# A cross-network tower on one core: low parts and products joined, group sums folded inside the loop, x stores moved to ScalarE

## Chip, cores and metric

One core of a Trainium2 chip runs the whole kernel. The metric is the device time of one execution in microseconds (us), the median of several runs. One further execution is recorded by the hardware profiler; every row below is from that one.

## What is computed

For 1024 samples, 32 embeddings of 64 numbers are looked up, sent through two layers of a compressed interaction network, and the result through a small dense tower:

```python
e = stack([tbl_f[ids[:, f]] for f in range(32)], axis=1)          # 1024 x 32 x 64
def cin_layer(h, x0, W, b):
    z = einsum('bhd,bmd->bhmd', h, x0).reshape(b, H * 32, d)
    return relu(einsum('bcd,oc->bod', z, W) + b)
out0 = cin_layer(e, e, W0, b0)                                    # 128 rows
direct1 = cin_layer(out0[:, :64], e, W1, b1)                      # 128 rows
z = sum(concat([out0[:, 64:], direct1], axis=1), axis=-1)         # over d: 1024 x 192
h = relu(concat([z, dense_ctx]) @ W_top1 + b_top1)
h = relu(h @ W_top2 + b_top2)
y = h @ W_top3
```

## The kernel before

The samples form G = 8 groups of 128. A block is four of the 64 dimensions d of one group: N = 512 columns. There are BPG = 16 blocks in a group and T = 128 in all, and every engine runs its own written-out list of work, block by block, held together by semaphores.

Features of a block. GpSimd gathers the embeddings of a group by 32 indirect DMAs (`gather`), spread over the blocks of the group before. ScalarE collects a block's columns (`stage_block`), TensorE turns them (`turn_features`), ScalarE copies them (`copy_x`), and SP stores them twice in a scratch tensor in DRAM, in one of four slots (`store_x`). SP loads them back from there in nine shifted arrangements, in the five parts of `LOADS`, into `feat` (two buffers by parity), and for two blocks at a time into `far_x` (`load_far`). All of SP's DMAs go out in the order of its list.

Layer 0 of block t+1 is worked on during step t. VectorE multiplies (`products0`, two instructions of two K tiles each), TensorE sums them in `out0` (`layer0`), and a last matmul, `layer0_far` (L673), adds what is left over from `far_stack`; it completes `out0`. I call it the far matmul. ScalarE then makes the hidden rows, `relu0` (L428, for pairs 0 to 3) and, a step later, `relu0_swapped` (for pairs 4 to 7).

Layer 1 has eight pairs of K tiles. VectorE writes each pair's product (`product1`). Seven pairs are split in a high and a low part, so that they can run as fast matmuls: ScalarE rounds the high part (`round_pair`, L412), and the low part is the difference, by GpSimd for pairs 0, 2, 3, 5 and 6 (`low_part`, L307, one instruction of 128 x 1024 each) and by VectorE for pairs 1 and 4. TensorE multiplies by the high part (`by_high`, L682 and L684) and by the low part (`by_low`, L691). Pair 7 isn't split (`plain`, L698). Semaphores `high_ready` and `low_by_pool` count in the order of the pairs, `split_used` frees the buffers for the next block. Sums over the blocks of each group are kept in `acc0` and `acc1` (`pool0`, `pool1`), one stretch of 512 columns for each group; `fold` (L573) sums the four d of all groups at the end, in two halves, and the tower follows.

The order on three engines is written out. TensorE, in step t: by_high 0, layer0 (t+1, pair 0), by_low 0, by_high 1, turn_features (t+4), layer0 (t+1, pair 1), layer0_far (t+1), by_low 1, then by_high and by_low of 2, 3, 4 and 5 in turn, plain, by_high 6, by_low 6. GpSimd: in odd blocks the far product for t+1 and t+2, low 0, in odd blocks the far low part, then low 2, 3, 5, 6, with one gather in an odd block and three in an even one between them. ScalarE, from the middle of step t:

```python
                round_pair(t, 4)
                if not (known(t) and t >= T - 4):
                    copy_x(t + 4, par)
                round_pair(t, 5)
                if not (known(t) and t == T - 1):
                    relu0(t + 1)
                round_pair(t, 6)
                if not (known(t) and t >= T - 2):
                    copy_base(t + 2, par)
```

VectorE, in step t: pairs 0 and 1, products0 (t+1, 0), pair 2, products0 (t+1, 1), low 1, pair 3, pool1 (t-1), pairs 4, 5, 6, low 4, pair 7, pool0 (t+1).

Of the kernel before, what the change touches and what calls it, by code (L numbers as in the profile page):

```python
# [6 lines left out]
def cin_tower_program(nc, ids, ident, w0_fwd, w0_rev, w0_far, w1, w1_plain, b1, dense, wt1a, wt1b, bt1, wt2, bt2,  # L7
# [7 lines left out]
    P = 128  # L15
# [36 lines left out]
    with ExitStack() as ctx:  # L52
# [36 lines left out]
        acc0 = sb("acc0", [P, G * N])  # L89
        acc1 = sb("acc1", [P, G * N])  # L90
# [5 lines left out]
        emb_flat = emb[:, :, :, :].rearrange("p f a d -> p (f a d)")  # L96
        top_a = emb_flat[:, 0:B]
        top_b = emb_flat[:, B:2 * B]
        wt1a_sb = emb_flat[:, 2 * B:2 * B + J1 * P]
        wt1b_sb = emb_flat[:, 2 * B + J1 * P:2 * B + 2 * J1 * P]  # L100
        wt2_sb = emb_flat[:, 2 * B + 2 * J1 * P:2 * B + (2 + J2) * J1 * P].rearrange("p (i j) -> p i j", j=J2 * P)
        wt2_flat = wt2_sb.rearrange("p i j -> p (i j)")
# [6 lines left out]
        wt2_high = w1_high[:, :, :, :].rearrange("p s t m -> p (s t m)")[:, 0:J1 * J2 * P]  # L109
        wt2_low = w1_low[:, :, :, :].rearrange("p s t m -> p (s t m)")[:, 0:J1 * J2 * P]  # L110
# [27 lines left out]
        acc_cleared = sem("acc_cleared")  # L138
        acc_biased = sem("acc_biased")
        top_loaded = sem("top_loaded")  # L140
        staged = sem("staged")
# [70 lines left out]
        def _(sp):  # L212
# [33 lines left out]
            def load_far(slot):  # L246

                for half in range(2):
                    src = bass.AP(scratch, (2 * slot * F + half * Q // 2) * N,
                                  [[2 * F * N, 2], [N, Q // 2], [1, N]])  # L250
# [12 lines left out]

            def step(t, s):

# [12 lines left out]
                if not (known(t) and t >= T - 4):  # L278
                    store_x(t + 4, s)
# [12 lines left out]
            sp.wait_ge(staged, T)  # L292
            sp.dma_start(top_a[0:HID, :], dense).then_inc(top_loaded, 16)
            sp.dma_start(wt1a_sb, wt1a).then_inc(top_loaded, 16)
            sp.dma_start(wt1b_sb, wt1b).then_inc(top_loaded, 16)
            sp.dma_start(wt2_sb, wt2).then_inc(top_loaded, 16)
# [5 lines left out]
        def _(pool):  # L302
            def low_part(t, i):
                j = SPLIT.index(i)
                wait(pool, high_ready, NSP * t + j + 1)
                wait(pool, split_used, NSP * (t - 1) + j + 1)
                nc.gpsimd.tensor_tensor(low[:, j, :, :], full[:, BY_POOL.index(i), :, :],  # L307
                                        high[:, j, :, :].bitcast(fp32), op=ALU.subtract).then_inc(low_by_pool, 1)
# [29 lines left out]
            def group(g, par):  # L338
                for c in range(BPG):
# [8 lines left out]
                    for n, i in enumerate(BY_POOL):  # L348
                        if more and c == AHEAD and n == 2:
# [4 lines left out]
                        low_part(t, i)  # L354
# [27 lines left out]
        def _(act):  # L382
# [108 lines left out]
            for t in range(T - 6, T):  # L491
                step(t, t % 2)
# [355 lines left out]
```

## Time and profile before

| | |
|---|---|
| time, median of 3 runs | 2093.15 us (2093.04 to 2093.45) |
| the profiled execution | 2093.69 us, its span 2091.9 us |
| mean granted clock of TensorE in it | 0.996 |
| PE, PEld, DVE, ACT, POOL busy | 96%, 65%, 94%, 75%, 92% of the span |

PE is TensorE's matmuls, PEld its weight loads, DVE VectorE, ACT ScalarE, POOL GpSimd, SP the engine that issues DMAs (SPq its list). A timeline row gives start and length in us, the engine, the line, the operation, what it writes and reads, shapes, and how many instructions the row joins ("x2"); in brackets the idle time ahead of it and what ended that. A matmul's end is modelled, and neighbours overlap. A window row gives the window, its length, and the busy time of PE, PEld, DVE, ACT and POOL with their instructions, then the granted clock as a share of full speed, the share of the DMA engines in use and GB/s.

### The profile page before, as it was taken

To read this page: it belongs to the slowest core of one execution; us is meant where nothing else is said; L and a number is where in the kernel's file an instruction comes from. 1 tells how busy PE (TensorE), PEld (TensorE's weight loads), DVE (VectorE), ACT (ScalarE), POOL (GpSimd) and SP (SyncE) were. 2 spreads that over 40 slices of the span, in tenths; PEclk is the share of its full clock that TensorE was granted. 3 is DMA by queue.
4 is the path that set the end of the run, shared out by engine and by line. 5 is a ranking of instruction groups with operands and counts; after the bars stand their busy time and mean duration, and the time that the engine had idled before them with its cause. 6 is when DMAs were issued, how large, how long until landed. Compare 5 with 4: busy or idle time off the path is not lost.

```text
span 2091.9 us, 33730 instructions
## 1 busy us (share of the span) xinstructions
PE 2003.9 (96%) x7256; PEld 1350.5 (65%) x7256; DVE 1968.2 (94%) x1818; ACT 1577.4 (75%) x2274; POOL 1932.4 (92%) x1036
## 2 busy tenths in 40 slices
PE   0399999999999999999999999999999999999999
PEld 0266666666666666666666666666666666666665
DVE  2399999999999999999999999999999999999996
ACT  1388778778777777877877877777787787778874
POOL 7399999999999999999999999999999999888882
PEclk9899999999999999999999999999999999999999
DMA  2577767777676676776767767677676776766660
GB/s 64 139 174 172 178 157 179 167 171 177 158 179 169 168 178 157 180 170 167 173 163 177 173 164 177 162 174 177 159 178 164 172 177 157 178 158 171 170 161 1
DMA packets 235824, 339.43 MB, mean 162 GB/s; under 512 B 46063, under 2 KB 79215, under 8 KB 235666
## 3 DMA queue, kind: packets, MB, share of 16 engines
q1 hardware_dynamic: 227602, 330.74, 64.5%
q0 software_dynamic: 8192, 8.40, 2.3%
q14 instruction: 26, 0.21, 0.0%
q8 instruction: 4, 0.07, 0.0%
HBM read 322.18 MB, written 16.78 MB: 162 GB/s over the span
## 4 chain that ended last, share of the span: by engine, by line
PE 82%; POOL 7%; issue 4%; DVE 3%; ACT 1%; DMA 1%; SPq 1%; DVEq 0%; ACTq 0%; POOLq 0%
PE out L667 18%; PE out L691 18%; PE out L682 17%; PE out L684 17%; PE out L698 9%; POOL low L307 3%; POOL emb L311 3%; PE out L673 1%; DVE full L540 1%; SPq L244 1%; ACT high L412 1%; DVE prod L525 1%; PE base L658 1%; DVE emb L573 1%; DVE full_ps L543 0%
## 5 line engine op out<-in xcount | busy, mean ns | idle before, releaser
L307 POOL TENSOR_TENSOR low<-full,high 128x1024 fp32r<-128x1024 f32 x640 | 1523.4, 2396 | 44.7 <-ACT high L412 36.6
L540 DVE TENSOR_TENSOR full<-hid,feat 128x1024 f32<-128x1024 f32 x640 | 768.0, 1217 | 6.3 <-ACT hid L428 1.8
L682 PE MATMUL out<-high,w_high 128*128 128x512 f32 x1792 | 761.7, 425 | 4.2 <-ACT high L412 4.2
L412 ACT ACTIVATE high<-full 128x1024 fp32r<-128x1024 f32 x640 | 664.9, 1048 | 115.6 <-DVE full L540 112.8
L684 PE MATMUL out<-high,w_low 128*128 128x512 f32 x1792 | 708.9, 396 | 0.0
L691 PE MATMUL out<-low,w_high 128*128 128x512 f32 x1792 | 619.7, 427 | 1.9 <-POOL low L307 1.8
L667 PE MATMUL out<-prod,w_sb 128*128 128x512 f32 x1024 | 484.3, 596 | 16.3 <-DVE prod L525 16.3
L691 PEld LDWEIGHTS out<-low,w_high 128*128 128x128 f32 x1792 | 334.2, 189 | 170.9 <-issue 60.1
L682 PEld LDWEIGHTS out<-high,w_high 128*128 128x128 f32 x1792 | 338.1, 189 | 111.2 <-issue 18.0
L684 PEld LDWEIGHTS out<-high,w_low 128*128 128x128 f32 x1792 | 337.3, 188 | 105.2 <-issue 30.6
L525 DVE TENSOR_TENSOR prod<-base,feat 128x1024 f32<-128x1024 f32 x256 | 310.9, 1215 | 52.2 <-ACT base L405 52.2
L550 DVE TENSOR_TENSOR low<-full_ps,high 128x1024 fp32r<-128x1024 f32 x256 | 311.7, 1218 | 24.4 <-ACT high L412 24.3
L543 DVE TENSOR_TENSOR full_ps<-hid,feat 128x1024 f32<-128x1024 f32 x256 | 313.0, 1223 | 0.0
L412 ACT ACTIVATE high<-full_ps 128x1024 fp32r<-128x1024 f32 x256 | 258.5, 1010 | 53.2 <-DVE full_ps L543 53.2
L435 ACT ACTIVATE hid<-out 32x512 f32<-32x512 f32 x512 | 288.0, 562 | 9.3
L667 PEld LDWEIGHTS out<-prod,w_sb 128*128 128x128 f32 x1024 | 185.9, 191 | 164.2 <-issue 141.2
L311 POOL DMA_INDIRECT emb<-in_tbl_dram,ids_now x224 | 217.1, 969 | 36.7 <-issue 26.2
L698 PE MATMUL out<-prod,w_plain_sb 128*128 128x512 f32 x512 | 240.6, 592 | 0.0
L421 ACT ACTIVATE far_stack<-far 32x512 fp32r<-32x512 f32 x192 | 120.8, 629 | 118.3 <-POOL far L319 116.8
L428 ACT ACTIVATE hid<-out 64x512 f32<-64x512 f32 x256 | 145.5, 568 | 47.3 <-PE out L673 45.8
L536 DVE TENSOR_TENSOR prod<-hid,feat 128x1024 f32<-128x1024 f32 x128 | 155.4, 1214 | 0.0
L698 PEld LDWEIGHTS out<-prod,w_plain_sb 128*128 128x128 f32 x512 | 97.0, 189 | 72.5 <-issue 61.2
(79 smaller groups left out, 825.5 us busy)
## 6 DMA issues: line engine op xcount, KB each, us to landing
feat<-features_by_row SPq DMA_DIRECT2D x2304, 128.0 KB, 3.1
features_by_row<-turned_x SPq DMA_DIRECT2D x256, 64.0 KB
far_x<-features_by_row SPq DMA_DIRECT2D x128, 64.0 KB
emb<-in_tbl_dram,ids_now POOLq DMA_INDIRECT x224
full<-in_w_dram SPq DMA_DIRECT2D x1, 1024.0 KB, 7.2
emb<-in_tbl_dram,ids_sb POOLq DMA_INDIRECT x32
emb<-in_wt_dram SPq DMA_DIRECT2D x1, 512.0 KB, 5.8
w_sb<-in_w_fwd_dram SPq DMA_DIRECT2D x1, 256.0 KB
```

The lines of the kernel that those rows point to most:

```text
L307: nc.gpsimd.tensor_tensor(low[:, j, :, :], full[:, BY_POOL.index(i), :, :], high[:, j, :, :].bitcast(fp32), op=ALU.subtract).then_inc(low_ ...
L412: nc.scalar.activation(high[:, j, :, :], src, ACT.Copy).then_inc(high_ready, 1)
L435: last = nc.scalar.activation(hid[1][Q * q:Q * q + Q, :], out0[Q * h:Q * h + Q, :], ACT.Relu)
L525: nc.vector.tensor_tensor(prod0[:, pair, :, :], twice(base[:, :]), feat[:, par, 1 + 2 * pair:3 + 2 * pair, :], op=ALU.mult)\
L540: nc.vector.tensor_tensor(full[:, n, :, :], hidden, partners, op=ALU.mult).then_inc(full_ready, 1)
L543: nc.vector.tensor_tensor(full_ps[:, :, :], hidden, partners, op=ALU.mult)\
L550: nc.vector.tensor_tensor(low[:, j, :, :], full_ps[:, :, :], high[:, j, :, :].bitcast(fp32), op=ALU.subtract).then_inc(low_by_dve, 1)
L667: last = nc.tensor.matmul(out0[:, :], w0_sb[:, 2 * pair + half, :], prod0[:, pair, half, :], start=(pair == 0 and half == 0), stop=False)
L682: nc.tensor.matmul(out1[par][:, :], w1_high[:, j, half, :], high[:, j, half, :], start=(i == 0 and half == 0), stop=False)
L684: nc.tensor.matmul(out1[par][:, :], w1_low[:, j, half, :], high[:, j, half, :], start=False, stop=False)
L691: mm = nc.tensor.matmul(out1[par][:, :], w1_high[:, j, half, :], low[:, j, half, :], start=False, stop=last and half == 1)
L698: mm = nc.tensor.matmul(out1[par][:, :], w1_plain_sb[:, half, :], prod1[:, half, :], start=False, stop=False)
```

## The change

It touches five things.

- Low parts: GpSimd's pairs 2 and 3, and its pairs 5 and 6, are one instruction each, over 128 x 2048. It waits for both high parts and adds two to `low_by_pool` at its end. Gathers keep their number per block.
- Products: `products0` is one instruction of four K tiles, and pairs 2 and 3, and 5 and 6, of layer 1 are one instruction each (`two_products1`).
- Group sums: `acc0` and `acc1` hold one group. The first block of a group writes them afresh, and `fold0` and `fold1` sum the four d of a group inside the loop, in its last block and in the first block of the next. The clearing and biasing of `acc` at the start go. The top weights get tiles of their own and are loaded at the start.
- x stores: ScalarE issues them, behind `round_pair(t, 5)` and ahead of `relu0(t + 1)`.
- Start: SP loads parts 0 and 1 of block 0 once x of block 0 is stored, then `far_x`, then the rest of block 0 and block 1. VectorE's setup waits for `ones_set`, which GpSimd sets behind its first 32 gathers. The far rows are interleaved otherwise in `far_x` and its weights.

TensorE's order of work in the loop is as it was. The core of the diff:

```diff
-            def store_x(t, slot):
-                wait(sp, x_copied, t + 1)
-                for copy in range(2):
-                    dst = bass.AP(scratch, (2 * slot + copy) * F * N, [[P, P], [1, P]])
-                    sp.dma_start(dst, turned_x[:, slot % 2, :]).then_inc(x_stored, 16)
...
+            def store_x(t, slot):
+
+                wait(act, x_copied, t + 1)
+                wait(act, x_stored, 32 * t)
+                for copy in range(2):
+                    dst = bass.AP(scratch, (2 * slot + copy) * F * N, [[P, P], [1, P]])
+                    nc.scalar.dma_start(dst, turned_x[:, slot % 2, :]).then_inc(x_stored, 16)
...
-            for t in range(2):
-                store_x(t, t)
-                sp.wait_ge(x_stored, 32 * (t + 1))
-                for part in range(len(LOADS)):
-                    load_features(t, part)
+            sp.wait_ge(x_stored, 32)
+            load_features(0, 0)
+            load_features(0, 1)
+            sp.wait_ge(x_stored, 64)
             load_far(0)
-            store_x(2, 2)
-            sp.wait_ge(x_stored, 96)
-            store_x(3, 3)
+            for part in range(2, len(LOADS)):
+                load_features(0, part)
+            for part in range(len(LOADS)):
+                load_features(1, part)
...
-            def low_part(t, i):
-                j = SPLIT.index(i)
-                wait(pool, high_ready, NSP * t + j + 1)
-                wait(pool, split_used, NSP * (t - 1) + j + 1)
-                nc.gpsimd.tensor_tensor(low[:, j, :, :], full[:, BY_POOL.index(i), :, :],
-                                        high[:, j, :, :].bitcast(fp32), op=ALU.subtract).then_inc(low_by_pool, 1)
+            def low_part(t, pairs):
+                j, n, k = SPLIT.index(pairs[0]), BY_POOL.index(pairs[0]), len(pairs)
+                wait(pool, high_ready, NSP * t + j + k)
+                wait(pool, split_used, NSP * (t - 1) + j + k)
+                nc.gpsimd.tensor_tensor(low[:, j:j + k, :, :], full[:, n:n + k, :, :],
+                                        high[:, j:j + k, :, :].bitcast(fp32), op=ALU.subtract)\
+                    .then_inc(low_by_pool, k)
...
-                    for n, i in enumerate(BY_POOL):
-                        if more and c == AHEAD and n == 2:
+                    for n, pairs in enumerate(((0,), (2, 3), (5, 6))):
+                        if more and c == AHEAD and n == 1:
...
-                        if todo and (n == 2 if c % 2 else n in (0, 2, 3)):
+                        if todo and (n == 1 or c % 2 == 0):
...
             stage_block(0, 0)
             stage_block(1, 1)
             copy_x(0, 0)
+            store_x(0, 0)
             copy_x(1, 1)
+            store_x(1, 1)
             stage_block(2, 0)
             stage_block(3, 1)
-            copy_x(2, 0)
-            copy_x(3, 1)
+            copy_x(2, 2)
+            store_x(2, 2)
+            act.wait_ge(w0_summed, 2)
+            nc.scalar.activation(w0_stack[:, :, :], w0_far_sb[:, 0, :, :], ACT.Copy).then_inc(w0_stack_rounded, 1)
+            copy_x(3, 3)
+            copy_base(0, 0)
+            store_x(3, 3)
             stage_block(4, 0)
-            copy_base(0, 0)
             round_far(0)
...
                 round_pair(t, 5)
+                if not (known(t) and t >= T - 4):
+                    store_x(t + 4, s)
                 if not (known(t) and t == T - 1):
                     relu0(t + 1)
                 round_pair(t, 6)
...
+            def products0(t, par):
+                wait(dve, base_ready, t + 1)
+                for pair in range(2):
+                    wait_features(dve, part_of(2 * pair), t, par)
+                wait(dve, prod0_used, Z0 // 2 * t)
+                nc.vector.tensor_tensor(prod0[:, :, :, :].rearrange("p i a n -> p (i a) n"), four_times(base[:, :]),
+                                        feat[:, par, 1:1 + Z0, :], op=ALU.mult).then_inc(prod0_ready, 2)
+
+            def two_products1(t, par, i):
+                way, k, _ = PAIRS[i]
+                n = BY_POOL.index(i)
+                wait(dve, hid1_ready if way else hid0_ready, t + 1)
+                wait_features(dve, part_of(k), t, par)
+                wait_features(dve, part_of(k + 2), t, par)
+                wait(dve, low_by_pool, NPOOL * (t - 1) + n + 2)
+                nc.vector.tensor_tensor(full[:, n:n + 2, :, :].rearrange("p i a n -> p (i a) n"),
+                                        four_times(hid[way][:, :]), feat[:, par, 1 + k:5 + k, :], op=ALU.mult)\
+                    .then_inc(full_ready, 2)
...
+            def fold0(g):
+                wait(dve, pooled0, BPG * (g + 1))
+                nc.vector.tensor_reduce(top_a[HID:P, bass.ds(g * P, P)], over_dimensions(acc0, slice(HID, P)),
+                                        axis=AX.X, op=ALU.add).then_inc(folded0, 1)
...
-            nc.vector.memset(acc1[:, :], 0.0).then_inc(acc_cleared, 1)
-            nc.vector.memset(acc0[:, :], 0.0).then_inc(acc_cleared, 1)
+            dve.wait_ge(ones_set, 1)
             dve.wait_ge(w0_loaded, 48)
...
                 product1(t, par, 0)
+                if c == BPG - 1:
+                    fold0(g)
                 product1(t, par, 1)
                 if more:
-                    products0(t + 1, 1 - par, 0)
-                product1(t, par, 2)
-                if more:
-                    products0(t + 1, 1 - par, 1)
+                    products0(t + 1, 1 - par)
                 low_part(t, 1)
-                product1(t, par, 3)
+                two_products1(t, par, 2)
                 if not (known(t) and t == 0):
-                    pool1(t - 1, 1 - par)
+                    pool1(t - 1, 1 - par, g if c == 1 else None)
                 product1(t, par, 4)
-                product1(t, par, 5)
-                product1(t, par, 6)
+                if c == 0 and not (known(t) and t == 0):
+                    fold1(g - 1)
+                two_products1(t, par, 5)
                 low_part(t, 4)
                 product1(t, par, 7)
```

## Rows read from the trace of the kernel before

**Rows 1.** The page, part 1: busy us, share of the span, instructions of each engine.
```profile
PE 2003.9 (96%) x7256; PEld 1350.5 (65%) x7256; DVE 1968.2 (94%) x1818; ACT 1577.4 (75%) x2274; POOL 1932.4 (92%) x1036
```

**Rows 2.** Windows: a group that gathers, then the last 15 blocks.
```profile
1070.00:1316.70 246.70, 246.36 (x899) 166.55 (x897) 241.87 (x225) 194.56 (x281) 240.85 (x130) 1.00 0.71 170
1809.20:2038.50 229.30, 229.30 (x840) 156.51 (x838) 226.79 (x211) 181.44 (x255) 197.85 (x91) 1.00 0.67 168
```

**Rows 3.** Timeline of PE: start, length, line, tiles, count; idle before and its releaser.
```profile
87.04 0.80 PE L673 MATMUL out<-far_stack,w_stack 98*128 98x512 f32 x1 [11.04 <-POOL far_stack L323]
...
99.04 0.80 PE L673 MATMUL out<-far_stack,w_stack 98*128 98x512 f32 x1
...
1137.91 0.73 PE L691 MATMUL out<-low,w_high 128*128 128x512 f32 x2
...
1147.09 0.80 PE L673 MATMUL out<-far_stack,w_stack 98*128 98x512 f32 x1
...
1153.32 0.63 PE L691 MATMUL out<-low,w_high 128*128 128x512 f32 x2
...
1161.06 1.88 PE L667 MATMUL out<-prod,w_sb 128*128 128x512 f32 x4
1162.38 0.80 PE L673 MATMUL out<-far_stack,w_stack 98*128 98x512 f32 x1
...
2038.48 0.80 PE L673 MATMUL out<-far_stack,w_stack 98*128 98x512 f32 x1
```

**Rows 4.** Timeline of ACT in the same block and the next.
```profile
1146.53 1.05 ACT L412 ACTIVATE high<-full 128x1024 fp32r<-128x1024 f32 x1
1147.92 1.15 ACT L428 ACTIVATE hid<-out 64x512 f32<-64x512 f32 x2 [0.34 <-PE out L673]
1148.99 1.05 ACT L412 ACTIVATE high<-full 128x1024 fp32r<-128x1024 f32 x1
...
1156.79 1.91 ACT L421 ACTIVATE far_stack<-far 32x512 fp32r<-32x512 f32 x3 [1.89 <-POOL far L319]
```

**Rows 5.** Timeline of POOL in the same stretch.
```profile
1152.14 0.96 POOL L311 DMA_INDIRECT emb<-in_tbl_dram,ids_now  x1 [0.16 <-issue]
...
1155.45 1.30 POOL L319 TENSOR_TENSOR far<-far_x 32x512 f32<-32x512 f32 x1
1156.70 2.39 POOL L307 TENSOR_TENSOR low<-full,high 128x1024 fp32r<-128x1024 f32 x1
1159.05 1.29 POOL L323 TENSOR_TENSOR far_stack<-far,far_stack 32x512 fp32r<-32x512 f32 x1
1160.30 4.75 POOL L307 TENSOR_TENSOR low<-full,high 128x1024 fp32r<-128x1024 f32 x2
```

**Rows 6.** Timeline of the prologue: POOL's gathers, DVE's clearing, the first matmuls.
```profile
5.94 3.47 DVE L577 MEMSET acc<- 128x4096 f32 x1 [0.80 <-issue]
7.07 3.71 POOL L311 DMA_INDIRECT emb<-in_tbl_dram,ids_sb  x1 [0.31 <-issue]
...
13.69 2.84 POOL L311 DMA_INDIRECT emb<-in_tbl_dram,ids_sb  x1 [0.30 <-issue]
14.06 2.35 DVE L594 TENSOR_SCALAR acc<-acc,b_sum 128x4096 f32<-128x4096 f32 x1
...
70.01 5.99 PE L667 MATMUL out<-prod,w_sb 128*128 128x512 f32 x8 [16.33 <-DVE prod L525]
```

**Rows 7.** Timeline of SP's list in the prologue.
```profile
50.49 0.81 SPq L230 DMA_DIRECT2D features_by_row<-turned_x  x2
52.74 1.16 SPq L237 DMA_DIRECT2D feat<-features_by_row  x2
...
67.25 1.09 SPq L237 DMA_DIRECT2D feat<-features_by_row  x2
```

**Rows 8.** Timeline of the end: folds on DVE, and PE behind them.
```profile
2063.28 7.50 DVE L573 TENSOR_REDUCE emb<-acc 128x512 f32<-128x2048 f32 x2
...
2067.17 1.96 PE L752 MATMUL full_ps<-emb 128*128 128x512 f32 x4 [0.27 <-DVE emb L573]
```

More of the change, by code:

```diff
@@ L291, in _ @@
             step(T - 3, 1)
[L292 to L296, printed above, removed]
             sp.wait_ge(top_act, 2 * J1 + 2 * J2 + 2)
@@ L484, in step @@
                     copy_base(t + 2, par)
-            step(0, 0)
-            step(1, 1)
-            with act.Fori(1, T // 2 - 3) as pair:
-                step(pair * 2, 0)
-                step(pair * 2 + 1, 1)
-            for t in range(T - 6, T):
-                step(t, t % 2)
-            act.wait_ge(top_loaded, 16 * 7)
+            for t in range(4):
+                step(t, t)
+            with act.Fori(1, T // 4 - 2) as four:
+                for s in range(4):
+                    step(four * 4 + s, s)
+            for t in range(T - 8, T):
+                step(t, t % 4)
+            act.wait_ge(top_loaded, 16 * 6)
             act.wait_ge(split_used, NSP * T)
-            nc.scalar.activation(wt2_high, wt2_flat, ACT.Copy).then_inc(wt2_rounded, 1)
             for half in range(2):
@@ L577, in _ @@
-            nc.vector.memset(acc0[:, :], 0.0).then_inc(acc_cleared, 1)
+                if begins is not None:
+                    wait(dve, folded1, begins)
+                    nc.vector.tensor_scalar(acc1[:, :], out1[par][:, :], b1_minus[:, 0:1], b1_sum[:, 0:1],
+                                            op0=ALU.max, op1=ALU.add).then_inc(pooled1, 1)
+                    return
+                wait(dve, pooled1, t)
+                nc.vector.scalar_tensor_tensor(acc1[:, :], out1[par][:, :], b1_minus[:, 0:1], acc1[:, :],
+                                               op0=ALU.max, op1=ALU.add).then_inc(pooled1, 1)
@@ L620, in step, with group @@
                 if more:
-                    pool0(t + 1)
-            step(0, 0)
-            step(1, 1)
-            with dve.Fori(1, T // 2 - 2) as pair:
-                step(pair * 2, 0)
-                step(pair * 2 + 1, 1)
-            for t in range(T - 4, T):
-                step(t, t % 2)
-            dve.wait_ge(top_loaded, 16 * 7)
-            dve.wait_ge(pooled0, T)
-            dve.wait_ge(pooled1, T - 1)
-            fold(acc1, slice(0, P), top_b, 0, folded1)
-            fold(acc0, slice(HID, P), top_a, 0, folded0)
-            pool1(T - 1, 1)
-            dve.wait_ge(pooled1, T)
-            fold(acc1, slice(0, P), top_b, 1, folded1)
-            fold(acc0, slice(HID, P), top_a, 1, folded0)
-            dve.wait_ge(wt2_rounded, 1)
-            nc.vector.tensor_tensor(wt2_low, wt2_flat, wt2_high.bitcast(fp32), op=ALU.subtract)\
-                .then_inc(wt2_split, 1)
+                    pool0(t + 1, g + 1 if c == BPG - 1 else None)
+            def group(g):
+                for c in range(BPG):
+                    step(g, c)
+            group(0)
+            with dve.Fori(1, G - 1) as g:
+                group(g)
+            group(G - 1)
+            pool1(T - 1, 1, None)
+            fold1(G - 1)
             for half in range(2):
@@ L800 @@
         for r in range(3):
-            rows = slice(F * r + F // 2 * block, F * r + F // 2 * (block + 1))
+            rows = slice(F * r + block, F * (r + 1), 2)
             far[rows, 0, block, :] = w0[:, h, h + F // 2].T
```

106 lines of the change are left out of this document (51 added, 55 removed).

## The prediction

> **What bounds the kernel now.** I read the busy shares first, and they name no bound: TensorE, VectorE and GpSimd all stand above 90% of the span [rows 1]. So I read by stage, in windows. In a group that still gathers (246.7 us for 16 blocks, 15.42 each) TensorE was busy all but 0.34 us and GpSimd 240.85 us. In the last 15 blocks, which gather nothing, a block takes 229.3/15 = 15.29 us, TensorE has no gap at all, and GpSimd is at 198 us [rows 2]. So TensorE's own work, some 15.3 us a block, is a floor, and in seven groups of eight GpSimd adds a little: its list goes from one instruction to the next and pauses only 0.16 us at a gather [rows 5]. From TensorE's second far matmul (99.04) to its 128th (2038.48) [rows 3] there are 126 intervals in 1939.4 us, 15.39 each. At 15.31 they would be 1929, so 10.4 us is all that relief of GpSimd can give. The rest is the prologue, 87 us to the first far matmul, and the end.
>
> What decides is the order within one block, read from the timelines of three engines [rows 3 to 5]. Block t+1's far matmul runs from 1147.09 to 1147.89; call its end zero. ScalarE's relu0 starts at +0.03 and takes 1.15. Behind it in ScalarE's list comes round_pair(t, 6), 1148.99 to 1150.04: the high part of pair 6 is there at +2.15. TensorE comes to by_low(t, 5) at 1153.32, +5.43, and from there to the end of the next far matmul (1162.38 + 0.80) its list takes 9.86 us; 5.43 + 9.86 = 15.29. Today the low part of pair 5 needs only round 5, which ended at 1147.58, before relu0 could start.
>
> **The change part by part: low parts.** GpSimd's low parts of pairs 5 and 6 become one instruction. It waits for the high parts of both and reports both at its end. TensorE's order isn't touched: by_low(t, 5) still stands ahead of plain and of pair 6. So a new chain closes: far matmul, relu0, round 6, the joint low part, by_low(t, 5), 9.86 us of TensorE, the next far matmul. The joint part starts at +2.15 and some 0.08 for the semaphore, +2.23. Its length is not in the trace. GpSimd's starts lie 1.25 apart for 512 elements (1155.45 to 1156.70) and 2.35 for 1024 (1156.70 to 1159.05), so 512 more cost 1.10, and one of 2048 takes 2.39 + 2 x 1.10 = 4.59; two of today's, back to back, took 4.75 [rows 5]. The instruction of 512 has 32 partitions. Were it dear by a fixed part alone, the fixed part would be 1.25 and the joint one 2.39 + 1.10 = 3.49. I take 4.59, nearest to the two back to back, and keep 3.49 and 4.75 as ends. So it ends at +6.82, which TensorE, due at +5.43, has to wait for. A pair of by_low behind such a wait took 0.73 (at 1137.91) [rows 3], 0.10 more than the 0.63 without, and 0.05 goes to the semaphore. The interval becomes 2.23 + 4.59 + 0.15 + 9.86 = 16.83 (16.99 at 4.75). Nothing can cover it, since each member waits for the one before.
>
> Pairs 2 and 3 have room. Their product, behind low_part(t, 1) on VectorE, ends near +10.5, both rounds at +12.5, and 4.59 more is +17.1; by_low(t, 2) is due at 16.8 + 1.4 = +18.2. In odd blocks GpSimd puts a gather (0.16 + 0.97), the far product (1.25), low 0 (2.35) and far low (1.25) behind the joint part's +6.8, and ScalarE's three far rounds (1.91) [rows 4] wait for the far product. Rounds 2 and 3 then end at +13.45, low 2 and 3 at +18.1, a gather at +19.2, where the next joint part could have begun at 16.83 + 2.23 = +19.06. That is 0.15 in each of the 56 odd blocks of the gathering groups: 8 us.
>
> **Products and folds.** Four K tiles in one VectorE instruction save a few hundredths each on an engine that now waits over 1 us a block: nothing. One small fold costs an eighth of two large ones, 7.50/8 = 0.94 [rows 8], twice a group. fold0 falls into VectorE's wait for round 1. fold1 delays the product of pairs 5 and 6 until about when copy_x ends: nothing, or 7 x 0.9 = 6 us if that cover goes. The group's first tensor_scalar replaces an instruction of its own size.
>
> **x stores by ScalarE.** Two DMA issues leave SP's list (0.81 us for two, [rows 7]) and stand between round 5 and relu0, where ScalarE idles only 0.34 us [rows 4]. No row shows ScalarE issue a DMA. If its sequencer issues them while round 5 runs (1146.53, 1.05 long), they are done near zero and cost nothing. If they begin when round 5 ends, relu0 is up to 0.65 late, and relu0 is on the chain: 126 x 0.65 = 82 us. I take nothing: ScalarE began round 6 at 1148.99 before relu0 had ended (1147.92 + 1.15), so its sequencer runs ahead of its pipe. Behind the issuing and its two waits stand relu0 and round 6; the store that it waits for is a block old. SP's next step waits for this store, which lands 2.25 after its issue as x0 did (50.49 to 52.74), near +3; SP has just issued its last loads then, and what it loads next is used a block later.
>
> **Prologue.** Two gathers took 3.71 and 2.84 where 0.97 is usual, 4.6 us too much [rows 6]. VectorE's memsets and biasing go, and its setup now waits until all gathers are issued. The second long gather ended at 16.53, 0.12 behind VectorE's tensor_scalar (14.06 + 2.35); the first ended 1.37 behind the memset (5.94 + 3.47). The Trainium skill, SBUF — State Buffer, section SBUF: two separate sides, says that a VectorE instruction in a 2-port mode shuts GpSimd out until it ends and some 115 ns more. By that rule the second stall is VectorE's and goes, and the first has another cause. I count both as gone; the first, 2.7 us, may be the 1 MB of weights then loading, with 1.3 MB more behind them now, and could stay or double.
>
> So x0, whose store was issued at 50.49, is stored 4.6 earlier, at 48.1. x1 was issued behind 18 loads and landed at 67.25 [rows 7]; now ScalarE issues it at 48.1 beside 6 loads: 52. The far loads follow at once, instead of behind the loads of two blocks, and land near 55.5. Part 2 of block 0, issued by 55.3, lands by 58. Then two products (2.4), eight slow passes of layer 0 (5.99, [rows 6]), a far matmul at 0.80 and hand-overs: 67.2. The far path (GpSimd, ScalarE behind its third store, GpSimd) is ready by 61.5. The first far matmul ended at 87.84, so 20.6 us are won; 13 if the first stall stays and grows, 25 if TensorE runs its passes at full pace. The Trainium skill, DMA: Bandwidth & Descriptors, section Issuing engines are not separate DMA queues, says that a store issued by another engine still shares the same 16 DMA engines and saves issue time alone. By it x1 would wait for the 6 loads all the same, and the gain, as an estimate, would be 17.
>
> **The end.** TensorE's idle 0.27 before the second half, and about 0.2 later, both behind the large folds [rows 8], go: 0.5. The weights' rounding and low part leave the end too, but lay beside TensorE's work there.
>
> **The sum,** against the profiled execution (2093.69, 0.54 above the median of the runs): 126 x 16.83 = 2120.6 less 1939.4 is +181.2; odd blocks +8; the same stall in block 126, behind the last interval, +1.5; prologue -20.6; end -0.5. Together +169.6: 2263.
>
> **The rivals.** (1) ScalarE's issues don't overlap: 0.65 more a block, 2345. Against it stands round 6 starting under relu0; for it the small gap of 0.34. (2) The joining saves nothing, the instruction doing what two did: 16.99 a block, 2283. (3) Faster. The place is by_low(t, 5), the price the joint part's length: it is met without a wait at 5.43 - 2.23 - 0.05 = 3.15 us or less. Then GpSimd's stalls go as well, and 20.6 + 0.5 + 10.4 = 31.5 us are won, 2062. With those 31.5 spread over 127 blocks the two kernels are even at 3.40. The far end from the rows, 3.49, lies just above that, the likely 4.59 far above.
>
> **How the numbers follow.** Forecast 0.62; (2) 0.08; (1) 0.20; (3) 0.06, and 0.02 for a time within 0.2%, about what a measurement of this kernel can tell from no change; 0.02 for something slower still. Range: below, a joint part of 4.5 (-11), odd blocks in time (-8), a prologue gain of 25 (-4): 2240; above, rival 1 and a little: 2350. Faster 0.06, same 0.02, slower 0.92.
>
> **What would show it.** Intervals of the far matmul near 16.8 in all groups, the last one too; TensorE idle some 1.4 us ahead of by_low(t, 5), ended by GpSimd's low part; that part 4.6 long and starting 2.2 behind the far matmul; relu0 still 0.03 behind it (else rival 1); the first far matmul near 66. I am wrong if TensorE waits elsewhere or not at all, or if the pauses slow it: eight passes behind an idle of 16.33 us took 5.99 us [rows 6], where four took 1.88 at full pace (at 1161.06) [rows 3].

## The result, and the profile after

The changed kernel takes 2288.36 us, median of 4 runs (2287.27 to 2289.10), against 2093.30 before (2093.04 to 2093.94) on the same chip: 1.0931 times, 95% interval 1.0912 to 1.095. The forecast was 2263 us in a range of 2240 to 2350. The profiled execution took 2287.27 us, its span is 2285.4, TensorE's mean granted clock 0.999.

The page of the profile after: busy shares, the chain that ended last by engine, and the groups of the low parts' two ends (count, busy us, mean ns, then idle time before them and what ended most of it).

```profile
PE 2041.3 (89%) x7256; PEld 1342.2 (59%) x7256; DVE 1950.0 (85%) x1443; ACT 1585.0 (69%) x2274; POOL 1890.0 (83%) x780
...
PE 54%; POOL 27%; issue 10%; ACT 4%; DVE 3%; ACTq 1%; DMA 1%; DVEq 0%; POOLq 0%; SPq 0%
...
L295 POOL TENSOR_TENSOR low<-full,high 128x2048 fp32r<-128x2048 f32 (+1 forms) x384 | 1480.6, 3864 | 309.1 <-issue 206.3
...
L718 PE MATMUL out<-low,w_high 128*128 128x512 f32 x1792 | 635.1, 436 | 178.4 <-POOL low L295 178.3
```

Against [rows 1], GpSimd has 256 instructions fewer and 42 us less to do, VectorE 375 fewer and 18 us less, and both stand idle more. TensorE now waits 178.3 us for GpSimd's low part, in one group of instructions: the by_low matmuls. That is most of the 195 us lost.

Windows of after: one gathering group of 16 blocks from far matmul to far matmul, then the last stretch up to the 128th far matmul. Columns as in [rows 2].

```profile
1208.41:1481.99 273.58, 251.36 (x898) 165.56 (x898) 242.62 (x179) 195.67 (x281) 236.19 (x98) 1.00 0.58 154
2000.00:2227.97 227.97, 210.61 (x756) 139.83 (x754) 203.33 (x150) 164.13 (x228) 172.30 (x55) 1.00 0.54 144
```

In the first, a block takes 17.10 us (273.58/16), where it took 15.42. TensorE idles 22 us of it, in the last stretch 17 of 228, where [rows 2] show 0.34 and none, and the clock is full in both. The loss doesn't hang on the gathers.

TensorE's timeline after, one block from far matmul (L700) to far matmul, with the first and the 128th:

```profile
65.85 0.79 PE L700 MATMUL out<-far_stack,w_stack 98*128 98x512 f32 x1
...
1207.60 0.80 PE L700 MATMUL out<-far_stack,w_stack 98*128 98x512 f32 x1
...
1215.35 0.73 PE L718 MATMUL out<-low,w_high 128*128 128x512 f32 x2 [1.34 <-POOL low L295]
...
1224.51 0.80 PE L700 MATMUL out<-far_stack,w_stack 98*128 98x512 f32 x1
...
2227.97 0.79 PE L700 MATMUL out<-far_stack,w_stack 98*128 98x512 f32 x1
```

ScalarE's in the same block (L410 is round_pair, L396 the x store, L426 relu0), then GpSimd's:

```profile
1206.65 1.05 ACT L410 ACTIVATE high<-full 128x1024 fp32r<-128x1024 f32 x1
1206.87 0.84 ACTq L396 DMA_DIRECT2D features_by_row<-turned_x  x2
1208.44 1.15 ACT L426 ACTIVATE hid<-out 64x512 f32<-64x512 f32 x2 [0.73 <-PE out L700]
1209.51 1.05 ACT L410 ACTIVATE high<-full 128x1024 fp32r<-128x1024 f32 x1
```

```profile
1210.69 4.60 POOL L295 TENSOR_TENSOR low<-full,high 128x2048 fp32r<-128x2048 f32 x1 [0.98 <-issue]
```

With the far matmul's end (1208.40) as zero: relu0 +0.04, round 6 ends +2.16, the joint low part of pairs 5 and 6 runs from +2.29 to +6.89, by_low(t, 5) starts at +6.95, the next far matmul ends 16.91 later. In [rows 3], by_low(t, 5) came at +5.43. The two store issues lie inside round 5, and relu0 starts as soon behind the far matmul as in [rows 4].

VectorE's timeline after, where its loop jumps back to its top. The loop's body is a whole group now, 16 blocks, and was two blocks before (L579 opens a group's sums, L608 is fold1):

```profile
1155.94 0.69 DVE L579 TENSOR_SCALAR acc<-out 64x512 f32<-64x512 f32 x1
1160.11 1.23 DVE L561 TENSOR_TENSOR full<-hid,feat 128x1024 f32<-128x1024 f32 x1 [3.48 <-issue]
...
1169.88 1.08 DVE L608 TENSOR_REDUCE top_b<-acc 128x512 f32 x1
```

VectorE stands 3.48 us there and waits for nothing that the profile shows. That block's interval is 18.59 us; the second interval of groups 2 to 6, each behind such a jump, takes 18.0 to 18.6, that of groups 1 and 7, which no jump precedes, 17.05 and 17.06.

The span's 193.5 us, by far matmuls: first far end 66.64 instead of 87.84 [rows 3], -21.2; on to the second, +0.6; the 126 intervals 2149.6 instead of 1939.4, +210.1; from the 128th to the end of the span 57.4 instead of 53.4, +4.0.

### The profile page after: what moved, and what is told of

Its sections match the earlier page's. It is cut to its first block, busy times and chain, and to the rows that moved or that the text cites. A ratio compares the mean times of both kernels' runs of the same rounds, so it can differ in the third digit from the quotient of the medians.

```text
span 2285.4 us, 31696 instructions
## 1 busy us (share of the span) xinstructions
PE 2041.3 (89%) x7256; PEld 1342.2 (59%) x7256; DVE 1950.0 (85%) x1443; ACT 1585.0 (69%) x2274; POOL 1890.0 (83%) x780
## 4 chain that ended last, share of the span: by engine, by line
PE 54%; POOL 27%; issue 10%; ACT 4%; DVE 3%; ACTq 1%; DMA 1%; DVEq 0%; POOLq 0%; SPq 0%
POOL low L295 25%; PE out L694 18%; PE out L725 9%; PE out L718 9%; PE out L711 7%; PE out L709 7%; ACT high L410 3%; POOL emb L300 2%; DVE full L546 1%; PE out L700 1%; ACT hid L426 1%; ACTq L175 1%; PE base L685 1%; DVE prod L535 0%; DVE full_ps L564 0%
## 5 line engine op out<-in xcount | busy, mean ns | idle before, releaser
L295 POOL TENSOR_TENSOR low<-full,high 128x2048 fp32r<-128x2048 f32 (+1 forms) x384 | 1480.6, 3864 | 309.1 <-issue 206.3
L410 ACT ACTIVATE high<-full 128x1024 fp32r<-128x1024 f32 x640 | 658.0, 1047 | 243.5 <-DVE full L546 231.8
L718 PE MATMUL out<-low,w_high 128*128 128x512 f32 x1792 | 635.1, 436 | 178.4 <-POOL low L295 178.3
L546 DVE TENSOR_TENSOR full<-hid,feat 128x2048 f32<-128x2048 f32 x256 | 584.0, 2281 | 0.0
L718 PEld LDWEIGHTS out<-low,w_high 128*128 128x128 f32 x1792 | 324.5, 189 | 395.6 <-POOL low L295 258.1
L535 DVE TENSOR_TENSOR prod<-base,feat 128x2048 f32<-128x2048 f32 x128 | 292.0, 2281 | 5.0 <-DMA feat<-features_by_row 4.8
L410 ACT ACTIVATE high<-full_ps 128x1024 fp32r<-128x1024 f32 x256 | 258.6, 1010 | 26.1 <-DVE full_ps L564 25.9
L426 ACT ACTIVATE hid<-out 64x512 f32<-64x512 f32 x256 | 145.5, 568 | 84.8 <-PE out L700 83.2
L561 DVE TENSOR_TENSOR full<-hid,feat 128x1024 f32<-128x1024 f32 x128 | 156.8, 1225 | 49.9 <-ACT hid L426 20.4
```

Source lines behind the costliest of these rows:

```text
L295: nc.gpsimd.tensor_tensor(low[:, j:j + k, :, :], full[:, n:n + k, :, :], high[:, j:j + k, :, :].bitcast(fp32), op=ALU.subtract)\
L410: nc.scalar.activation(high[:, j, :, :], src, ACT.Copy).then_inc(high_ready, 1)
L535: nc.vector.tensor_tensor(prod0[:, :, :, :].rearrange("p i a n -> p (i a) n"), four_times(base[:, :]), feat[:, par, 1:1 + Z0, :], op=ALU.m ...
L546: nc.vector.tensor_tensor(full[:, n:n + 2, :, :].rearrange("p i a n -> p (i a) n"), four_times(hid[way][:, :]), feat[:, par, 1 + k:5 + k, ...
L718: mm = nc.tensor.matmul(out1[par][:, :], w1_high[:, j, half, :], low[:, j, half, :], start=False, stop=last and half == 1)
```

## The experiments

Ratios are to before (2091.3 to 2093.9 us) on the same chip.

**Pairs 5 and 6 joined, nothing else.** Before, with one edit beside the form of `low_part` that takes several pairs:

```diff
-                    for n, i in enumerate(BY_POOL):
+                    for n, pairs in enumerate(((0,), (2,), (3,), (5, 6))):
```

> The kernel before with one edit: GpSimd's low parts of pairs 5 and 6 are one instruction; products, stores, folds and prologue stay. Theory A (the order: the joint part waits for round 6, which stands behind relu0, so that far matmul, relu0, round 6, joint part and by_low of pair 5 close a chain) expects the interval of the far matmul at 16.9 us in every group, the last one too, and 2093 + 126 x 1.5 + 3 = 2285 us. Theory B (the joined products of VectorE are what holds the changed kernel up) expects the old interval of 15.4 and 2085 to 2095 us.

2290.99 us, 1.0946 times (1.0914 to 1.0977). Intervals are 16.91 in all groups, the last too, with none of the odd blocks late. TensorE's and GpSimd's timelines of this kernel:

```profile
1123.93 0.73 PE L692 MATMUL out<-low,w_high 128*128 128x512 f32 x2 [1.37 <-POOL low L307]
```

```profile
1119.26 4.62 POOL L307 TENSOR_TENSOR low<-full,high 128x2048 fp32r<-128x2048 f32 x1 [2.96 <-issue]
```

This one edit costs as much as the whole change (197.9 us against 195.1). Beside it the changed kernel starts 21 us earlier, and spends 15.8 of them again in its 126 intervals (2149.6 against 2133.8).

**The same, with round 6 ahead of relu0.** If the chain runs from the far matmul through relu0 to round 6, a round 6 that no longer stands behind relu0 must give the time back.

```diff
                 round_pair(t, 5)
+                round_pair(t, 6)
                 if not (known(t) and t == T - 1):
                     relu0(t + 1)
-                round_pair(t, 6)
```

> The kernel with only pairs 5 and 6 joined, and ScalarE's round of pair 6 put ahead of relu0 instead of behind it. The joint instruction is as long as before. Theory A expects the joint part to start 1.4 us earlier, near 0.8 us behind the far matmul, so that by_low of pair 5 hardly waits; what is next late is relu0 itself, now behind round 6, some 0.7 us: intervals of 15.4 to 15.8 us and 2095 to 2145 us. If the length of the joint instruction or its coarse grain is to blame wherever it stands (theory C), the interval stays at 16.9 and the time at 2285 us.

2158.01 us, 1.031 (1.028 to 1.034): two thirds come back, with the joint part as long as before. In the last group intervals are 15.3 and 15.4 in turn, with the joint part at +0.8. In gathering groups odd blocks stay at 16.5. GpSimd's timeline of such a block (its far matmul ends at 1137.93), and TensorE's:

```profile
1136.23 2.39 POOL L307 TENSOR_TENSOR low<-full,high 128x1024 fp32r<-128x1024 f32 x1
1138.78 0.99 POOL L312 DMA_INDIRECT emb<-in_tbl_dram,ids_now  x1 [0.16 <-issue]
1139.78 6.93 POOL L307 TENSOR_TENSOR low<-full,high 128x2048 fp32r<-128x2048 f32 x2
```

```profile
1144.44 0.74 PE L692 MATMUL out<-low,w_high 128*128 128x512 f32 x2 [0.91 <-POOL low L307]
```

High part 6 is there at +0.6, but low 3 and the gather hold GpSimd until +1.85, and the joint part ends at +6.5. The expectation had left GpSimd's own list out; it misses by 13 us. relu0 begins 0.6 later here, and in the last group that costs 0.13 a block at most: the price was that round 6 stood behind it.

**The changed kernel with pairs 5 and 6 apart**, 2 and 3 and the products joined:

```diff
-                    for n, pairs in enumerate(((0,), (2, 3), (5, 6))):
+                    for n, pairs in enumerate(((0,), (2, 3), (5,), (6,))):
...
-                        if todo and (n == 1 or c % 2 == 0):
+                        if todo and (n == 1 if c % 2 else n in (0, 1, 2)):
```

> The changed kernel with the low parts of pairs 5 and 6 apart again; pairs 2 and 3 stay joined, the joined products too. Theory A expects TensorE's wait ahead of by_low of pair 5 to go. Next late is then VectorE's joint product of pairs 5 and 6: round 5 ended 16.2 us behind the relu0 before it, 0.4 of that a wait for TensorE that should go, so intervals of 15.4 to 15.8 us, 2075 to 2130 us in all. Theory B expects the interval to stay near 16.9 and the time near 2287 us.

2172.71 us, 1.038 (1.035 to 1.0411), a miss. Even blocks are back at 15.3, odd ones take 16.9. TensorE's timeline in an odd block:

```profile
1135.42 0.73 PE L718 MATMUL out<-low,w_high 128*128 128x512 f32 x2 [1.45 <-POOL low L295]
```

This is by_low(t, 2): the joint part of pairs 2 and 3 ends at about +2.8 there, and TensorE wants it at +1.24. The prediction's "room" for these pairs was the room that the longer interval had made.

**Pairs 2 and 3 joined on before**, edited as above, with `((0,), (2, 3), (5,), (6,))`:

> The kernel before with one edit: GpSimd's low parts of pairs 2 and 3 are one instruction; all else as before. The prediction gave pairs 2 and 3 room, but counted it in intervals of 16.8 us. At 15.3 the room is smaller: in odd blocks ScalarE's round 3 ends 13.0 us behind the far matmul, since three far rounds stand ahead of it, the joint part then ends at 17.7, and by_low of pair 2 is due at 16.7. Theory A expects odd blocks 1.0 us longer and even ones as now, 2093 + 64 = 2145 to 2160 us. If pairs 2 and 3 have room at any interval, as the prediction said, GpSimd is relieved and the time is 2083 to 2093 us.

2120.66 us, 1.0133 (1.0113 to 1.0153): the loss is there, its size over-estimated. Odd blocks of gathering groups take 15.95 us (before 15.47), even ones 15.31 as before, the last group 15.3: without gathers the joining is free. An odd block in GpSimd's and TensorE's timelines:

```profile
1146.60 4.60 POOL L307 TENSOR_TENSOR low<-full,high 128x2048 fp32r<-128x2048 f32 x1 [0.71 <-issue]
```

```profile
1151.24 0.73 PE L692 MATMUL out<-low,w_high 128*128 128x512 f32 x2 [0.36 <-POOL low L307]
```

GpSimd stands idle 0.71 ahead of it, for the second high part (round 3 ended at 1146.46), with a list that has no time to lose.

**The products joined on before**, in the change's order:

```diff
-                    products0(t + 1, 1 - par, 0)
-                product1(t, par, 2)
-                if more:
-                    products0(t + 1, 1 - par, 1)
+                    products0(t + 1, 1 - par)
                 low_part(t, 1)
-                product1(t, par, 3)
+                two_products1(t, par, 2)
...
-                product1(t, par, 5)
-                product1(t, par, 6)
+                two_products1(t, par, 5)
```

> The kernel before with the joined products alone (four K tiles in one VectorE instruction, in the order of the change); low parts, stores, folds and prologue stay. In the run with pairs 5 and 6 apart the last group's interval was 15.7, not 15.3. Theory A expects the same here, from the chain relu0, VectorE's products with the wait for round 1, joint product of 5 and 6, round 5, next relu0: intervals of 15.6 to 15.9 and 2125 to 2150 us. If that 15.7 came from the joint part of pairs 2 and 3, the interval here is 15.4 and the time 2090 to 2100 us.

2129.89 us, 1.0177 (1.0157 to 1.0198). Intervals are 15.76 and 15.6 (before 15.47 and 15.31), and 15.6 to 15.75 in the last group, as in the run with pairs 5 and 6 apart. VectorE's timeline, and ScalarE's at round 5 and relu0:

```profile
1139.02 2.28 DVE L529 TENSOR_TENSOR prod<-base,feat 128x2048 f32<-128x2048 f32 x1
1141.94 1.23 DVE L565 TENSOR_TENSOR low<-full_ps,high 128x1024 fp32r<-128x1024 f32 x1 [0.64 <-ACT high L412]
```

```profile
1149.46 1.06 ACT L412 ACTIVATE high<-full 128x1024 fp32r<-128x1024 f32 x1 [0.16 <-DVE full L540]
1150.54 1.15 ACT L428 ACTIVATE hid<-out 64x512 f32<-64x512 f32 x2
```

Joined, they save 0.06 to 0.07 each (2.28 against 2.35 for two in one row), but pair 2's product no longer fills VectorE's wait for round 1: 0.64 idle. Round 5 then waits for the joint product of pairs 5 and 6, and relu0, due at +0.04 behind the far matmul, starts at about +0.37. Only the 16.9 us interval had hidden this.

**VectorE's loop written out** in the changed kernel, so that nothing jumps back:

```diff
-            group(0)
-            with dve.Fori(1, G - 1) as g:
+            for g in range(G):
                 group(g)
-            group(G - 1)
```

> The changed kernel with VectorE's loop over the groups written out (8 groups in a row, no jump back); nothing else. In the changed kernel the second interval of groups 2 to 6 is 18.0 to 18.6 us rather than 17.06, and VectorE stands idle 3.48 us for no releaser ahead of the first product of such a group. If that is the jump back of its loop, which is now 16 blocks long, the long intervals go: 5 x 1.2 = 6 us, 2281 us. If it is the fold in the loop (theory of the prediction: up to 0.9 us a group if its cover goes), they stay, and the time stays at 2287 us.

2282.18 us, 1.0903 (1.0872 to 1.0935). VectorE's timeline at the same place:

```profile
1154.48 0.69 DVE L579 TENSOR_SCALAR acc<-out 64x512 f32<-64x512 f32 x1
1155.41 1.22 DVE L561 TENSOR_TENSOR full<-hid,feat 128x1024 f32<-128x1024 f32 x1 [0.23 <-ACT hid L426]
```

The idle 3.48 is 0.23, and the second interval of groups 2 to 6 is 17.06 to 17.15, with fold1 still in that block: the jump had cost the 6 us. Other blocks of that parity take 16.91, so the fold costs at most 0.25 a group here.

**The x stores of the loop by SyncE again** in the changed kernel:

```diff
                 load_features((s + 2) % 4, 2)
+                if not (known(t) and t >= T - 4):
+                    store_x(t + 4, s)
...
                 round_pair(t, 5)
-                if not (known(t) and t >= T - 4):
-                    store_x(t + 4, s)
```

> The changed kernel with the x stores of the loop issued by SyncE again (after the loads of block 0's features of that step, as before the change); those ahead of the loop stay with ScalarE. Theory A (a store's issue runs beside round 5 and costs nothing): no change against the changed kernel, 2284 to 2291 us, relu0 still begins 0.04 us behind the end of the far matmul. Rival (the two issues delay what ScalarE does next, 0.65 us a block): about 2205 us.

2286.69 us, 1.0926 (1.0904 to 1.0948): no change. Rival 1 falls.

**VectorE's setup without its wait for `ones_set`** in the changed kernel, for the gathers of the start:

```diff
-            dve.wait_ge(ones_set, 1)
             dve.wait_ge(w0_loaded, 48)
```

> The changed kernel without VectorE's wait for ones_set, so that its setup (two sums, seven low parts of weights, all reading two tiles in SBUF) runs at 9 to 14 us beside the first gathers; no memset, no biasing. If such instructions hold GpSimd's gathers off, some of the gathers between 9 and 17 us take longer than 0.95 us and staging begins later than 44.4 us, by 0.5 to 3 us. If only the memset and the tensor_scalar of the kernel before did, every gather takes 0.95 and staging begins at 44.4. The time stays within 4 us of 2287 us either way.

2288.26 us, with the first far matmul ending at 66.63, as before this edit (66.64). VectorE's timeline, then GpSimd's gathers beside it:

```profile
10.13 2.47 DVE L619 TENSOR_TENSOR w_low<-full,w_high 128x256 fp32r<-128x256 f32 x7 [3.17 <-ACT w_high L440]
```

```profile
10.80 0.94 POOL L300 DMA_INDIRECT emb<-in_tbl_dram,ids_sb  x1 [0.30 <-issue]
12.05 1.02 POOL L300 DMA_INDIRECT emb<-in_tbl_dram,ids_sb  x1 [0.30 <-issue]
```

The setup's instructions hold a gather by 0.08 at most, and starting them early brings nothing. So the two long gathers of [rows 6] didn't go because of the wait; they went with the clearing and the biasing over 128x4096. For the tensor_scalar that fits the times. For the memset it isn't shown: no run has it alone, and the first memset of before, of the same form, ran from 1.67 to 5.14 beside two gathers that took 1.12 and 0.95, where they take 1.11 and 0.94 without it.

**All low parts and products apart**, in the old order, and VectorE's loop written out; what stays of the change is the start, the folds in the loop and ScalarE's stores:

```diff
-                    for n, pairs in enumerate(((0,), (2, 3), (5, 6))):
+                    for n, pairs in enumerate(((0,), (2,), (3,), (5,), (6,))):
...
-                two_products1(t, par, 5)
+                product1(t, par, 5)
+                product1(t, par, 6)
```

> The changed kernel with all low parts and all products apart again, in the order of the kernel before, and VectorE's loop written out. Left of the change: the prologue, the sums folded in the loop, x stores by ScalarE. Theory A (what costs is joining, through the order of the engines) expects the interval of before, 15.4 in gathering groups and 15.3 in the last, and the prologue's 21 us won: 2068 to 2078 us, faster than before. Theory D (ScalarE's stores or the folds cost in the loop too, once the joint low part no longer covers them) expects intervals of 15.7 or more and 2100 us or more.

2068.50 us (2068.32 to 2068.63, 4 runs), 0.9884 times before (0.9867 to 0.99): faster than both. Its 126 intervals take 1939.1 us, as before (1939.4); the first far matmul ends at 63.83, 24.0 earlier than before, and 2.8 earlier than in the changed kernel, where TensorE's first pass waits for one joint product of four K tiles. The end is 1.4 shorter, without VectorE's large folds.

**Two tries to go on from there.** Two blocks now take 15.47 + 15.31 = 30.78 us with gathers. First, the gather of odd blocks behind low 5 instead of low 3:

```diff
-                        if todo and (n == 2 if c % 2 else n in (0, 2, 3)):
+                        if todo and (n == 3 if c % 2 else n in (0, 2, 3)):
```

> The kernel with all low parts and products apart, VectorE's loop written out (2068.50 us), and one more edit: in odd blocks GpSimd issues the gather behind the low part of pair 5 instead of pair 3. Theory: the 0.16 us by which the interval of an odd block is longer than an even one (15.47 against 15.31) is that gather, which lets the low part of pair 5 start at +3.0 instead of +2.3 behind the far matmul; moved, low 5 ends at about +4.7, low 6 near +8.2, before TensorE wants it at +8.56, and odd intervals fall to 15.31: 56 blocks x 0.16 = 9 us, 2058 to 2062 us. Rival (low 6 then ends last, or the 0.16 us is the far part's work of odd blocks): 2066 us or more.

2068.36 us, 0.9882 (0.9866 to 0.9899): nothing won, a miss. Low 5 moved from +3.0 to +2.1 in odd blocks as meant, and those fell to 15.3, but the even ones rose to 15.5, their relu0 0.2 late. The move left GpSimd's work of two blocks as it was.

Second, pairs 2 and 3 joined in even blocks alone:

```diff
-                    for n, pairs in enumerate(((0,), (2,), (3,), (5,), (6,))):
+                    for n, pairs in enumerate(((0,), (2,), (3,), (5,), (6,)) if c % 2 else ((0,), (2, 3), (5,), (6,))):
...
-                        if todo and (n == 2 if c % 2 else n in (0, 2, 3)):
+                        if todo and (n == 2 if c % 2 else n in (0, 1, 2)):
```

> The kernel with all low parts and products apart, VectorE's loop written out (2068.50 us), with the low parts of pairs 2 and 3 in one instruction again, in even blocks only. Theory: where gathers run, two blocks take 30.78 us because GpSimd's work of two blocks fills them (ten low parts of 2.37, four gathers of 0.96 and the 0.16 ahead of each, far work 1.25 x 2: 30.7 us); one joint instruction for two saves 0.14 us (4.60 against 2 x 2.37), and it ends at about +0.4 behind the far matmul, before TensorE wants it at +1.24. Then two blocks fall to 30.62 to 30.64, 56 pairs x 0.15 = 8 us: 2059 to 2063 us. Rival 1 (another engine, VectorE at 30.66 us of 30.78, holds the two blocks): 2066 to 2070 us. Rival 2 (the low part of pair 2 comes late): intervals of 15.6 or more in even blocks, 2075 us or more.

2072.10 us, 0.9899 (0.9883 to 0.9916), 3.6 us slower than with all apart: again a miss in the time. The intervals say more. Behind the first group, and as long as gathers run, two blocks take 30.9 to 31.3 us among the first six of a group, where they took 30.8 with all apart. From the seventh block on they take 30.6 to 30.7, as the theory has it; two late in the group take more in both kernels, and here some 0.1 less. GpSimd's timeline, first early in a group, then later in it, and VectorE's fold ahead of the first:

```profile
1083.73 7.10 POOL L295 TENSOR_TENSOR low<-full,high 128x1024 fp32r<-128x1024 f32 x3
1090.99 0.96 POOL L300 DMA_INDIRECT emb<-in_tbl_dram,ids_now  x1 [0.16 <-issue]
1092.49 4.60 POOL L295 TENSOR_TENSOR low<-full,high 128x2048 fp32r<-128x2048 f32 x1 [0.54 <-issue]
...
1184.38 4.59 POOL L295 TENSOR_TENSOR low<-full,high 128x2048 fp32r<-128x2048 f32 x1
```

```profile
1061.68 1.08 DVE L608 TENSOR_REDUCE top_b<-acc 128x128 f32<-128x512 f32 x1
```

Three low parts in a row take 7.10, so one more by itself costs 2.37 and the joint one saves 0.14. Early in the group it first stands 0.54 idle for its second high part. VectorE is late there: behind fold1 it has no idle time for three blocks. That the fold is the cause is argued, as no run has this without folds. Later in the group the joint part starts at once.

Those later blocks tell which engine sets the 30.78. With all apart, such a window reads:

```profile
1093.12:1123.90 30.78, 30.78 (x113) 20.79 (x113) 30.66 (x30) 24.37 (x35) 30.09 (x17) 1.00 0.72 176
```

VectorE's 30.66 looks the fuller, but GpSimd's 30.09 and four pauses of 0.16 at gathers make 30.73. Taking 0.14 off GpSimd's work took some 0.15 off two blocks, with VectorE's work as it was and VectorE idle for 0.3 to 0.4 us of them. So GpSimd sets the 30.78, and rival 1 falls.

## Why the prediction was right, and where it was not

- **The chain.** Shown, link by link: relu0 +0.04 (+0.03 forecast), round 6 to +2.16 (+2.15), the joint part 4.60 long (4.59), by_low(t, 5) behind it, and 16.91 us a block in all groups. Joining 5 and 6 alone gives the loss, moving round 6 gives two thirds of it back. Mis-sized by 0.08 a block: the joint part starts at +2.29, not +2.23, and the rest lies behind its end. Over 126 intervals that is 10 us. The joint part's length came from the price of 512 more elements; the far end, 3.49, and rival 3 fall with it. Rival 2 falls too: the joint part saves 0.15 over two in a row. Its 2283 us lies nearer the measured time than the forecast's 2263, but by chance: what the forecast lacked came from other places, told below.
- **Odd blocks** are 0.17 later than even ones (0.15 forecast), 1.5 us more in all: in one, the joint part of 2 and 3 ends at +1.31, a gather follows, and the joint part of 5 and 6 starts at +2.46. Joining 5 and 6 alone has no such lateness.
- **"Pairs 2 and 3 have room"** and **"products: nothing"** hold only beside the joined 5 and 6. On before they cost 28 and 37 us. The prediction counted their cover from the new interval, which was right for the sum, but it never said what they cost if that cover is gone.
- **The folds.** "Nothing, or 6 us if that cover goes": 6 us are lost, at that place, but not by the fold's length. VectorE's jump back took 3.48 us; the forecast had no term for the changed loop. fold1 took 1.08, not 0.94, and cost at most 0.25 a group with the loop written out. The first group's second interval, 19.56, adds 2.6: TensorE waits there for both joint parts, 2.44 at 83.05 and 1.28 at 88.80. With 10 and 1.5 from above these make 20 of the 21 us by which the intervals exceed the forecast's +189.
- **x stores by ScalarE** cost nothing. The two issues take 0.84 on ScalarE's list and lie beside round 5; the argument from round 6 starting under relu0 held.
- **The start** won 21.2 us (20.6). Of the first 32 gathers all but the very first take 0.94 or 0.95, with the weights still loading beside them, 1.3 MB more than before: the prediction's other suspect for the first long gather, the loading, isn't borne out. The Trainium skill, SBUF — State Buffer, section SBUF: two separate sides, has a GpSimd that a VectorE instruction in a 2-port mode shuts out go on some 115 ns behind that instruction's end; the second stall's 0.12 agrees with that, the first one's 1.37 behind the memset doesn't. What held the first stays open.
- **x1's store.** The prediction's estimate of 17 us for the start let it stand behind six loads. That didn't hold: it was issued at 47.79, and the far loads that wait for it followed at 51.06, 0.17 behind the last issue of those six. That is 3.27 us, where x0's store, issued at 45.69, was followed by the first load that waits for it after 2.03. The Trainium skill, DMA: Bandwidth & Descriptors, section Issuing engines are not separate DMA queues, says that DMAs of several engines interleave on the same 16 DMA engines; the 1.2 us more agree with that, a wait for all six loads was the prediction's own step.
- **The end** cost 4.0 us more, where +1.0 was forecast. The stall in block 126 is there, 1.35 us of idle time and 1.6 with the hand-over. Missed is the last block: nothing of a next block fills TensorE's list, so by_low(127, 2) waits for the joint part of 2 and 3, 2.14 us, or 2.3 with the hand-over, and some 1.5 us go in slower passes behind it. The tower gives 1.4 back, not 0.5. TensorE's timeline and windows there (the eighth column is the granted clock):

```profile
2245.42 0.85 PE L718 MATMUL out<-low,w_high 128*128 128x512 f32 x2 [2.14 <-POOL low L295]
2246.07 0.63 PE L709 MATMUL out<-high,w_high 128*128 128x512 f32 x1
```

```profile
2246.00:2248.00 2.00, 2.00 (x6) 1.54 (x5) 0.00 (x0) 0.00 (x0) 2.00 (x1) 0.50 0.00 0
2248.00:2250.00 2.00, 2.00 (x7) 1.58 (x7) 0.00 (x0) 0.00 (x0) 2.00 (x1) 0.67 0.00 0
2250.00:2252.00 2.00, 2.00 (x10) 1.57 (x9) 0.00 (x0) 0.00 (x0) 0.40 (x1) 1.00 0.03 8
```

## What to carry to other kernels

Joining two instructions makes the first consumer wait for the last producer: before counting the tens of nanoseconds saved, write down which inputs the joint one needs that the first half didn't, and whether the thing that makes them waits for the consumer's own result. A cost found to be hidden is hidden by something; price each part of a change once beside the others and once alone, since the part that hides it may be the one to undo.

## What the runs showed of the hardware

- VectorE idled 2.86 to 3.48 us at the five jumps back of a loop whose body is 16 blocks, and 0.23 at the place of the 3.48 with the loop written out. The Trainium skill, Runtime: NRT & Kernel Launch, section Instruction fetch mechanics, says that a taken branch whose target lies outside the pages at hand forces a fetch before execution goes on, and that kernels prefer to be unrolled for that reason, among others. The trace agrees: the idle time has no releaser, writing the loop out gave 6 us back, and the profile counts 63 packets of instructions in queue 14 with the jumps, 46 without.
- Idle times of some 1.3 us ahead of by_low(t, 5) left the granted clock at 1.00 in the windows of the loop. Behind the one of 2.14 us, which ended at 2245.42, it stood at 0.50, 1.2 of 2.4 GHz, and was full again in the window from 2250. Behind one of 2.44 us early in the run, which ended at 83.05, it stayed full, so the pause's length alone doesn't tell these two apart:

```profile
83.00:84.00 1.00, 0.95 (x4) 0.82 (x5) 1.00 (x2) 0.98 (x2) 0.85 (x1) 1.00 0.90 272
```

- A joint low part of 128x2048 on GpSimd took 4.60 us where two in a row of 128x1024 took 4.75: GpSimd saves 0.15 by it, and VectorE 0.07 (2.28 against 2.35).
- A copy of 128x32 by GpSimd took 2.50 us beside VectorE's setup in the changed kernel, and 0.21 in the kernel without the setup's wait, where nothing ran beside it. GpSimd's timeline after, and VectorE's:

```profile
44.48 2.50 POOL L316 COPY ids_now<-ids_sb 128x32 int32<-128x32 int32 x1 [0.97 <-DMA emb<-in_tbl_dram,ids_sb]
```

```profile
44.48 2.43 DVE L620 TENSOR_TENSOR w_low<-full,w_high 128x256 fp32r<-128x256 f32 x7
```

It ended 0.07 behind the setup's seven instructions. The Trainium skill, SBUF — State Buffer, section SBUF: two separate sides, names VectorE instructions with two SBUF inputs as ones that shut out a GpSimd operation that reads SBUF: the copy agrees, while the gathers beside the same instructions lost 0.08 at most. As the first far matmul ended at 66.64 in the one and 66.63 in the other, the copy isn't on the path.
